# A fused attention layer: ternary passes, a layer norm, a bias row and a weight gate at other places

## The chip, the cores and the metric

The kernel runs on all 8 cores of one Trainium2 chip. Each core computes 4096 of the 32768 tokens by itself; no core waits for another. The metric is the device time of one execution in microseconds (us), which is that of the slowest core. Each core has TensorE (PE, matrix products into PSUM), VectorE (DVE), ScalarE (ACT), GpSimd (POOL) and SyncE (SP). In this kernel SP issues nearly all DMAs and POOL issues those of the four attention weights; the DMA engines themselves, 16 of them, are shared by both.

## The reference

The input x has 2 sequences of 16384 tokens with 1024 features. A layer norm gives xn; the output is x plus a local attention of xn (16 heads of 64, each token sees itself and three tokens on either side) plus a ternary linear layer of xn.

```python
xn = (x - mean) / sqrt(var + eps)
q, k, v = xn @ w_q + b_q, xn @ w_k + b_k, xn @ w_v + b_v       # 16 heads of 64
scores = einsum('bhsd,bhskd->bhsk', q, k_win) / 8               # 7 neighbours, -inf outside
out = einsum('bhsk,bhskd->bhsd', softmax(scores), v_win)
attn = out.reshape(b, s, h) @ w_o + b_o
scale = max(mean(abs(weight)), 1e-5)
w_ternary = clip(round(weight / scale), -1, 1)
x = x + attn + einsum('bsi,oi->bso', xn, w_ternary * scale)
```

## The kernel before

The core's tokens come as 33 input tiles of 128 rows (number r). Attention goes by 34 windows (number i, or n) of 122 queries against 128 keys; four windows make a block (b) for which queries and keys are projected together. The output goes by 32 tiles of 128 rows (t).

Every instruction is written by hand into one list for each engine; nothing is reordered later. `q.do` appends an instruction, `q.dma` a DMA and `q.need` a wait, so the order of the calls in the program is the order on each engine, on SP too. An engine that waits holds all that follows in its list.

The start, ahead of the loop: SP loads input tiles 0 to 4, POOL loads wq; the first tiles are normalised and transposed on PE. Then SP loads tiles 5 to 7, POOL the first half of wk (columns 0 to 511, in two DMAs, called parts), and SP the eight blocks of the ternary layer's weight (`wf_load`, 512 KB each). These lie in buffers that have other uses later: blocks 0 to 3 in xr, 4 and 5 in xnt2 (the place of block 2's transposed inputs), 6 in et, 7 in att. After `q.need("gpsimd", ("wf", 4))`, line 599, POOL loads the second half of wk, then wv and wo, each in two halves of two parts. PE projects the queries of blocks 0 and 1 and the keys of block 0; DVE sums the absolute weights, and the scale follows.

A ternary pass (`wf_tern`, lines 545 and 548) is two DVE instructions that make one block of 128 rows ternary. The eight passes, numbered 0 to 7, take the blocks 6, 7, 4, 5, 0, 1, 2, 3; brow serves them as scratch. Before the change they stand at six places: 0 to 5 ahead of the loop, 6 and 7 within its step 0.

For a window and each half of the heads (hf 0 and 1) the chain is: `scores` on PE (line 364, into p_s, shared by all), `mask_max` on DVE (mask addition 379, which frees p_s for the next scores, and maximum 386), `exps` on ACT (394), `weights` on DVE (reciprocal 401, product 407, gives en), `e_transpose` as a transposing DMA by SP (413, gives et), `att_v` on PE (424) and `att_evict` on ACT (441). `weights` of the next window on the same half also waits until et has landed. `v_job` (336) and `v_evict` (349) give the window's values.

The loop's step s works on window n = s + 1 up to its weights, and on window s from `att_v` on. The output of tile t comes in the step in which its last window is ready (tile 0 in step 1): `f_proj` (463, ternary) and `o_proj` (478) add up in p_f, `out_add` (495) on DVE adds `xr`, which is the input plus the bias row, added on POOL (`xr_bias`, 490). The bias row `brow` is b_o, loaded by SP (763), plus b_v through w_o (`bias_half`, 16 matmuls of line 556 in two halves, additions 561 on DVE). In the first four steps, layer norms for block 2 run as well: `stats` (214), `rstd` on ACT, `normalise` (235), and a transposing DMA by SP (254) into xnt2; SP loads tile r + 3 behind it (207). Input tile 7 is wanted in xnt2 too. From step 4 on, the steps also project the next block's queries and keys.

Of the kernel before, what the change touches and what calls it, by code (L numbers as in the profile page):

```python
# [21 lines left out]
BW = 4  # L22
# [26 lines left out]
def first_tile(b):  # L49
    return BQ * b // KW  # L50


def last_tile(b):
    return (TQ * (BW * b + nwin(b)) + KW - TQ - 1) // KW
# [43 lines left out]
def build_program():  # L98
# [17 lines left out]
    with contextlib.ExitStack() as st:  # L116
# [449 lines left out]
        def bias_row():  # L566
            bias_half(0)
            bias_half(1)
# [30 lines left out]
        q.need("gpsimd", ("wf", 4))  # L599
# [30 lines left out]
        def some_terns(lo, hi):  # L630
            for j, k in terns[lo:hi]:
                wf_tern(j, k)
# [7 lines left out]
        some_terns(2, 4)  # L640
# [5 lines left out]
        weights(0, 0)  # L646
# [3 lines left out]
        some_terns(4, 6)  # L650
# [9 lines left out]
        e_transpose(0, 0)  # L660
        e_transpose(0, 1)


        def stats_of_step(s):

            b = 2 + s // BW
            r = first_tile(b) + 1 + s % BW if b < NB else NL
            return r if b < NB and r <= last_tile(b) else None

        def layer_norm_step(s):  # L670
            b, r = 2 + s // BW, stats_of_step(s)
            if r is not None:
                normalise(r)
                if s % BW == 0:
                    xn_by_dma(b, r - 1)
                xn_by_dma(b, r)
                if r + NX < NL:
                    x_load(r + NX)
# [7 lines left out]
        for s in range(NW):  # L686
# [17 lines left out]
            if n < NW:  # L704
                scores(n, 0)
                mask_max(n, 0)
                if s == 0:
                    some_terns(6, 7)
                if s == 1:
                    layer_norm_step(0)  # L710
                    stats(stats_of_step(1))
                    rstd(stats_of_step(1))
# [6 lines left out]
                if s == 0:  # L719
                    k_job(1, 7, "scalar")  # L720
                if not qk:
                    output_step(s)
# [8 lines left out]
            if after is not None and s >= 1:  # L731
                stats(after)
# [9 lines left out]
            if s == 0:  # L742
                some_terns(7, 8)
# [12 lines left out]
            if after is not None and s >= 1:  # L756
                rstd(after)
# [3 lines left out]
            if s == 0:  # L761
                q.need("sync", "wft")
                q.dma("sync", "bo", lambda e: e.dma_start(brow[:, :], bo_h[:, :]), "bo")
                for k in range(3):
                    xr_load(k)
            if t == 0:
                bias_row()
                xr_bias(0)
# [91 lines left out]
```

How the kernel before makes its waits and increments, by code:

```python
        def run(e, items):  # L784
            for f, sem, n in items:
                if f is None:
                    e.wait_ge(sems[sem], n)
                elif sem is None:
                    f(e)
                else:
                    f(e).then_inc(sems[sem], n)
```

## Time and profile before

| | before |
|---|---|
| time, median of 3 runs | 677.96 us (674.39 to 679.91) |
| the profiled execution | 677.06 us |
| its span, slowest core (core 3) | 675.5 us |
| spans of the 8 cores | 666.8 to 675.5 us |
| PE busy | 636.6 us, 94% |
| DVE busy | 435.9 us, 65% |
| ACT busy | 374.3 us, 55% |
| POOL busy | 87.6 us, 13% |
| DMA moved, mean rate over the span | 91.19 MB, 135 GB/s |

The profile shows one execution, on its slowest core. Its time is counted from the start of the program on the device to its end; the span is counted from the first to the last instruction of a core, so that the execution's own time is 1.56 us above the span. A timeline row has the start in us from the span's start, the duration of the merged instructions in us, the engine, the line, what is written from what, and in brackets how long the engine was idle before and what ended the wait. The granted clock is the share of full speed that TensorE was given in a stretch.

### The profile page before, as it was taken

The numbers are of one execution on the slowest core, as the hardware profiler recorded it, in microseconds if no ns is written. First come the engines' busy times: TensorE is split into PE (matmuls) and PEld (weight loads), VectorE is DVE, ScalarE is ACT, GpSimd is POOL, SyncE is SP. The second block draws the span as 40 slices with busy tenths as digits, with TensorE's granted clock in tenths as the row PEclk, the third lists the DMA queues.
The fourth block names the chain that finished last, engine by engine and source line by source line (L and its number), as shares of the span: only waits on it lengthen the run. The fifth ranks groups of instructions, "written<-read, shape, count | busy, mean of one in ns | idle before, by whom it ended". The sixth has DMA issues, their size and how long they took to land.

```text
span 675.5 us, 11728 instructions; the slowest of 8 cores (666.8 to 675.5 us)
## 1 busy us (share of the span) xinstructions
PE 636.6 (94%) x3906; PEld 297.3 (44%) x3906; DVE 435.9 (65%) x535; ACT 374.3 (55%) x1418; POOL 87.6 (13%) x52
## 2 busy tenths in 40 slices
PE   1888996799999999999999999999999999999997
PEld 1343443344444444444444444444444444455544
DVE  6247766986676666676656666667666755566663
ACT  3454565655555555656555555555656555565573
POOL 1004000421111001111111110111011111111110
PEclk9999897999999999999999999999999999999999
DMA  9999988687455654546552665544463433333533
GB/s 194 205 222 250 158 108 194 155 216 154 126 141 141 157 141 128 98 122 115 133 140 79 156 141 141 141 98 130 109 131 89 100 80 95 93 96 103 145 82 94
DMA packets 130091, 91.19 MB, mean 135 GB/s; under 512 B 107888, under 2 KB 116464, under 8 KB 130032
## 3 DMA queue, kind: packets, MB, share of 16 engines
q1 hardware_dynamic: 121584, 82.05, 48.4%
q0 software_dynamic: 8448, 8.39, 8.9%
q8 instruction: 32, 0.52, 0.3%
q14 instruction: 27, 0.22, 0.1%
HBM read 55.82 MB, written 16.78 MB: 107 GB/s over the span
## 4 chain that ended last, share of the span: by engine, by line
PE 78%; DMA 10%; ACT 4%; DVE 3%; issue 3%; POOL 1%; SPq 0%; DVEq 0%; ACTq 0%; POOLq 0%
PE p_p L311 15%; PE p_p L336 15%; PE p_f L463 14%; PE p_f L478 14%; PE p_p L293 13%; DMA wk_b<-wk 3%; ACT sm L394 3%; PE p_a L424 3%; PE p_s L364 3%; DMA wq_b<-wq 2%; DMA x<-x 2%; DMA xnt<-wft 2%; DMA et<-en 1%; DVE sm L379 1%; DVE en L407 1%
## 5 line engine op out<-in xcount | busy, mean ns | idle before, releaser
L394 ACT ACTIVATE sm<-sm,nmx 122x128 f32<-122x128 f32 x544 | 210.7, 392 | 18.6 <-DVE nmx L386 18.6
L490 POOL TENSOR_TENSOR xr<-xr,brow 128x1024 f32<-128x1024 f32 x32 | 75.4, 2358 | 510.5 <-DMA xr<-x 445.9
L311 PE MATMUL p_p<-xnt,wk_b 128*128 128x494 bf16 (+1 forms) x576 | 124.9, 364 | 3.7 <-DMA wk_b<-wk 3.7
L293 PE MATMUL p_p<-xnt,wq_b 128*128 128x488 bf16 (+1 forms) x576 | 123.6, 362 | 4.9 <-DMA wq_b<-wq 2.4
L336 PE MATMUL p_p<-wv_b,xnt 128*128 128x512 bf16 x544 | 123.5, 380 | 1.5 <-DVE brow L561 1.5
L301 ACT ACTIVATE qt<-p_p,bq 128x488 bf16<-128x488 f32 (+1 forms) x72 | 46.0, 639 | 130.5 <-PE p_p L293 130.5
L463 PE MATMUL p_f<-wft_b,xnt 128*128 128x512 bf16 x496 | 114.1, 384 | 2.1 <-DVE xr L495 2.1
L478 PE MATMUL p_f<-wo_b,att 128*128 128x512 bf16 x496 | 113.0, 379 | 0.5 <-ACT att L441 0.3
L394 ACT ACTIVATION_READ_ACCUMULATOR sm<-sm,nmx 122x1 f32 x544 | 104.6, 192 | 0.0
L379 DVE TENSOR_TENSOR sm<-p_s,mk_sb 122x1024 f32<-122x1024 f32 x68 | 82.9, 1219 | 32.7 <-PE p_s L364 32.7
L349 ACT CAST v<-p_p 128x512 bf16<-128x512 f32 x68 | 39.0, 575 | 100.4 <-PE p_p L336 100.4
L407 DVE TENSOR_TENSOR en<-sm,rec 122x1024 bf16<-122x1024 f32 x68 | 83.6, 1229 | 12.1 <-DVE rec L401 11.9
L386 DVE TENSOR_REDUCE nmx<-sm 122x8 f32<-122x1024 f32 x68 | 83.0, 1220 | 7.0
L322 DVE TENSOR_SCALAR kt<-p_p,bias_sb 128x494 bf16<-128x494 f32 (+1 forms) x56 | 38.4, 687 | 71.9 <-PE p_p L311 71.9
L293 PEld LDWEIGHTS p_p<-xnt,wq_b 128*128 128x128 bf16 x576 | 55.8, 99 | 63.6 <-issue 9.2
L311 PEld LDWEIGHTS p_p<-xnt,wk_b 128*128 128x128 bf16 x576 | 56.1, 99 | 61.8 <-issue 7.5
L336 PEld LDWEIGHTS p_p<-wv_b,xnt 128*128 128x128 bf16 x544 | 50.4, 98 | 61.6 <-issue 1.9
L463 PEld LDWEIGHTS p_f<-wft_b,xnt 128*128 128x128 bf16 x496 | 46.5, 99 | 57.4 <-issue 4.7
L478 PEld LDWEIGHTS p_f<-wo_b,att 128*128 128x128 bf16 x496 | 45.0, 97 | 56.2 <-issue 5.3
L401 DVE RECIPROCAL rec<-den 122x8 f32<-122x8 f32 x68 | 13.1, 193 | 68.2 <-ACT sm L394 68.2
L441 ACT ACTIVATE att<-p_a,wab 128x488 bf16<-128x488 f32 (+16 forms) x98 | 48.9, 531 | 6.4 <-PE p_a L424 6.2
L214 DVE BATCH_NORM_STATS2 bst<-x 128x6 f32<-128x512 f32 x62 | 39.6, 681 | 3.0 <-DMA x<-x 2.8
(62 smaller groups left out, 279.6 us busy)
## 6 DMA issues: line engine op xcount, KB each, us to landing
xr<-x SPq DMA_DIRECT2D x32, 512.0 KB, 4.6
x<-x SPq DMA_DIRECT2D x31, 512.0 KB, 4.4
out<-xr SPq DMA_DIRECT2D x31, 512.0 KB, 3.3
wq_b<-wq POOLq DMA_DIRECT2D x4, 512.0 KB, 14.8
wk_b<-wk POOLq DMA_DIRECT2D x4, 512.0 KB, 11.4
xr<-wft SPq DMA_DIRECT2D x4, 512.0 KB, 8.5
wv_b<-wv POOLq DMA_DIRECT2D x4, 512.0 KB, 21.1
wo_b<-wo POOLq DMA_DIRECT2D x4, 512.0 KB, 32.6
```

Source lines behind the costliest of these rows:

```text
L293: q.do("tensor", lambda e, k=k: e.matmul(bank[:, 0:m], w_b["wq"][:, k * H + 128 * c:k * H + 128 * c + 128], rows_of(b, k, BQ * b + 3, m), ...
L301: q.do("scalar", lambda e: e.activation(qt[b % 2][:, c * BQ:c * BQ + m], bank[:, 0:m], AF.Identity, bias=bq8[:, c:c + 1], scale=0.125), (" ...
L311: q.do("tensor", lambda e, k=k: e.matmul(bank[:, 0:m], w_b["wk"][:, k * H + 128 * c:k * H + 128 * c + 128], rows_of(b, k, BQ * b, m), star ...
L336: q.do("tensor", lambda e, k=k: e.matmul(bank, rows_of(b, k, TQ * i, KW), w_b["wv"][:, k * H + 512 * jh:k * H + 512 * jh + 512], start=(k ...
L379: q.do("vector", lambda e: e.tensor_tensor(heads(sm[hf]), heads(p_s), mk[0:TQ, KW * mt:KW * mt + KW][:, None, :].broadcast_to([TQ, 8, KW]) ...
L386: q.do("vector", lambda e: e.tensor_reduce(nmx[hf][0:TQ, :], heads(sm[hf]), AX.X, ALU.max, negate=True), ("nmx", i, hf))
L394: q.do("scalar", lambda e, h=h: e.activation(sm[hf][0:TQ, KW * h:KW * h + KW], sm[hf][0:TQ, KW * h:KW * h + KW], AF.Exp, bias=nmx[hf][0:TQ ...
L407: q.do("vector", lambda e: e.tensor_tensor(heads(en[hf]), heads(sm[hf]), rec[hf][0:TQ, :][:, :, None].broadcast_to([TQ, 8, KW]), ALU.mult) ...
L441: q.do("scalar", lambda e, done=done, at=at, m=m: e.activation(att[:, :].rearrange("p (c n) -> p c n", c=8, n=AR)[:, 4 * hf:4 * hf + 4, at ...
L463: q.do("tensor", lambda e, k=k, col=col, n=n, acc=acc: e.matmul(acc, rows_of(b, k, KW * t + 3, KW), w_b["wft"][:, k * H + col:k * H + col ...
L478: q.do("tensor", lambda e, k=k, col=col, n=n, acc=acc, lo=lo: e.matmul(acc, att[:, lo:lo + KW], w_b["wo"][:, k * H + col:k * H + col + n], ...
L490: q.do("gpsimd", lambda e: e.tensor_tensor(xr[t % NR][:, :], xr[t % NR][:, :], brow[:, :], ALU.add), ("xrb", t))
```

## The change

- POOL's gate for the second half of wk, wv and wo is ternary weight block 2 instead of 4.
- All ternary passes stand ahead of the loop: pass 4 with passes 2 and 3, and 5 to 7 after window 0's second mask. Window 0's first `weights` move behind that mask.
- `layer_norm_step(0)`, which is normalise(8), the transposing DMAs of input tiles 7 and 8 and the load of tile 11, moves from step 1 to a place ahead of the loop, in front of passes 5 to 7. The statistics of tile 9 go to step 0 of the loop.
- The load of bo and the first three loads of xr move from the end of step 0 to a place between the two transposes of window 0's weights.
- The two bias halves move from the end of step 1, ahead of `o_proj(0)`, to its front, after window 2's values.

The diff, without the two functions that move up unchanged:

```diff
-        def bias_row():
-            bias_half(0)
-            bias_half(1)
...
-        q.need("gpsimd", ("wf", 4))
+        q.need("gpsimd", ("wf", 2))
...
         mask_max(0, 0)
         some_terns(1, 2)
         stats(8)
-        some_terns(2, 4)
+        some_terns(2, 5)
         k_job(1, 1, "scalar")
...
         rstd(8)
-        weights(0, 0)
         k_job(1, 2, "scalar")
         scores(0, 1)
         mask_max(0, 1)
-        some_terns(4, 6)
+        weights(0, 0)
+        layer_norm_step(0)
+        some_terns(5, 8)
...
         k_job(1, 6, "scalar")
         e_transpose(0, 0)
+
+        q.need("sync", "wft")
+        q.dma("sync", "bo", lambda e: e.dma_start(brow[:, :], bo_h[:, :]), "bo")
+        for k in range(3):
+            xr_load(k)
         e_transpose(0, 1)
...
                 scores(n, 0)
                 mask_max(n, 0)
-                if s == 0:
-                    some_terns(6, 7)
-                if s == 1:
-                    layer_norm_step(0)
-                    stats(stats_of_step(1))
-                    rstd(stats_of_step(1))
                 v_job(n, 0)
...
                 if s == 0:
                     k_job(1, 7, "scalar")
+                if s == 1:
+                    bias_half(0)
+                    bias_half(1)
...
-            if after is not None and s >= 1:
+            if after is not None:
                 stats(after)
...
-            if s == 0:
-                some_terns(7, 8)
...
-            if after is not None and s >= 1:
+            if after is not None:
                 rstd(after)
             if n < NW:
                 weights(n, 1)
                 e_transpose(n, 1)
-            if s == 0:
-                q.need("sync", "wft")
-                q.dma("sync", "bo", lambda e: e.dma_start(brow[:, :], bo_h[:, :]), "bo")
-                for k in range(3):
-                    xr_load(k)
             if t == 0:
-                bias_row()
                 xr_bias(0)
```

DVE, from pass 6 to the first mask of window 2, before (sm0, en0 belong to the first half of the heads, sm1, en1 to the second; brow<-xr2 and brow<-xr3 begin passes 6 and 7; rows 3 and 4 are window 1's second mask, and the weights are window 1's):

```order
L545 TENSOR_SCALAR brow<-xr2,wab 128x1024
L548 SCALAR_TENSOR_TENSOR wft_b<-xr2,wab,brow 128x1024 [waits s_vector]
L379 TENSOR_TENSOR sm1<-p_s,mk_sb 122x1024 [waits s_tensor]
L386 TENSOR_REDUCE nmx1<-sm1 122x8 [waits s_vector]
L401 RECIPROCAL rec0<-den0 122x8 [waits s_scalar]
L407 TENSOR_TENSOR en0<-sm0,rec0 122x1024 [waits s_vector,s_te0]
L545 TENSOR_SCALAR brow<-xr3,wab 128x1024
L548 SCALAR_TENSOR_TENSOR wft_b<-xr3,wab,brow 128x1024 [waits s_vector]
L401 RECIPROCAL rec1<-den1 122x8 [waits s_scalar]
L407 TENSOR_TENSOR en1<-sm1,rec1 122x1024 [waits s_vector,s_te1]
L379 TENSOR_TENSOR sm0<-p_s,mk_sb 122x1024 [waits s_tensor]
L386 TENSOR_REDUCE nmx0<-sm0 122x8 [waits s_vector]
```

DVE, from the end of window 0's second mask, after the change (passes 5 to 7 are brow<-xr1, xr2 and xr3; xn0<-x2 is normalise(8)):

```order
L401 RECIPROCAL rec0<-den0 122x8 [waits s_scalar]
L407 TENSOR_TENSOR en0<-sm0,rec0 122x1024 [waits s_vector]
L235 TENSOR_SCALAR xn0<-x2,mv0 128x1024 [waits s_scalar]
L545 TENSOR_SCALAR brow<-xr1,wab 128x1024
L548 SCALAR_TENSOR_TENSOR wft_b<-xr1,wab,brow 128x1024 [waits s_vector]
L545 TENSOR_SCALAR brow<-xr2,wab 128x1024
L548 SCALAR_TENSOR_TENSOR wft_b<-xr2,wab,brow 128x1024 [waits s_vector]
L545 TENSOR_SCALAR brow<-xr3,wab 128x1024
L548 SCALAR_TENSOR_TENSOR wft_b<-xr3,wab,brow 128x1024 [waits s_vector]
L401 RECIPROCAL rec1<-den1 122x8 [waits s_scalar]
L407 TENSOR_TENSOR en1<-sm1,rec1 122x1024 [waits s_vector]
```

In the changed kernel window 0's first weights and normalise(8) come ahead of the last three passes, and window 0's second weights behind them; between window 1's weights no pass is left, as the rows that follow show, which stand behind window 1's two masks, and where bst1<-x0 is the statistics of tile 9:

```order
L214 BN_STATS bst1<-x0 128x6 [waits s_x4]
L214 BN_STATS bst1<-x0 128x6
L219 BN_AGGR mv1<-bst1 128x2 [waits s_vector]
L401 RECIPROCAL rec0<-den0 122x8 [waits s_scalar]
L407 TENSOR_TENSOR en0<-sm0,rec0 122x1024 [waits s_vector,s_te0]
L401 RECIPROCAL rec1<-den1 122x8 [waits s_scalar]
L407 TENSOR_TENSOR en1<-sm1,rec1 122x1024 [waits s_vector,s_te1]
L379 TENSOR_TENSOR sm0<-p_s,mk_sb 122x1024 [waits s_tensor]
L386 TENSOR_REDUCE nmx0<-sm0 122x8 [waits s_vector]
```

SP, behind the loads of input tiles 8 to 10, before (et<-en0 and et<-en1 are the transposes of the two halves; xnt2<-xn1 and xnt2<-xn0 those of input tiles 7 and 8; x2<-x after them loads tile 11):

```order
L413 DMA_TRANSPOSE et<-en0 128x8x128 [waits s_vector]
L413 DMA_TRANSPOSE et<-en1 128x8x128 [waits s_vector]
L413 DMA_TRANSPOSE et<-en0 128x8x128 [waits s_vector,s_tensor]
L413 DMA_TRANSPOSE et<-en1 128x8x128 [waits s_vector,s_tensor]
L763 DMA brow<-bo 128x1024
L485 DMA xr0<-x 128x1024
L485 DMA xr1<-x 128x1024
L485 DMA xr2<-x 128x1024
L254 DMA_TRANSPOSE xnt2<-xn1 128x8x128
L254 DMA_TRANSPOSE xnt2<-xn0 128x8x128 [waits s_vector]
L207 DMA x2<-x 128x1024
```

SP at the same place, after the change:

```order
L254 DMA_TRANSPOSE xnt2<-xn1 128x8x128 [waits s_vector]
L254 DMA_TRANSPOSE xnt2<-xn0 128x8x128 [waits s_vector]
L207 DMA x2<-x 128x1024
L413 DMA_TRANSPOSE et<-en0 128x8x128
L676 DMA brow<-bo 128x1024 [waits s_vector]
L485 DMA xr0<-x 128x1024
L485 DMA xr1<-x 128x1024
L485 DMA xr2<-x 128x1024
L413 DMA_TRANSPOSE et<-en1 128x8x128 [waits s_vector]
L413 DMA_TRANSPOSE et<-en0 128x8x128 [waits s_vector,s_tensor]
L413 DMA_TRANSPOSE et<-en1 128x8x128 [waits s_vector,s_tensor]
```

The transposes of input tiles 7 and 8 and the load of tile 11 now stand ahead of window 0's first transpose, and bo and three xr loads between its first and its second.

## Rows read from the trace of the kernel before

**Rows 1.** The page, its head.

```profile
span 675.5 us, 11728 instructions; the slowest of 8 cores (666.8 to 675.5 us)
```

**Rows 2.** Timeline of PE, core 3: start, duration, line, count, idle before.

```profile
68.19 11.04 PE L311 MATMUL p_p<-xnt,wk_b 128*128 128x494 bf16 x40 [3.70 <-DMA wk_b<-wk]
...
96.92 0.41 PE L424 MATMUL p_a<-et,v 128*64 128x122 bf16 x8 [0.92 <-ACT att L441]
...
97.59 3.63 PE L336 MATMUL p_p<-wv_b,xnt 128*128 128x512 bf16 x16
106.46 0.61 PE L364 MATMUL p_s<-kt,qt 64*128 64x128 bf16 x8 [5.25 <-DVE sm L379]
...
107.55 5.28 PE L463 MATMUL p_f<-wft_b,xnt 128*128 128x512 bf16 x16
...
128.29 3.61 PE L463 MATMUL p_f<-wft_b,xnt 128*128 128x512 bf16 x16 [1.94 <-DVE xr L495]
```

**Rows 3.** Slices of 1 us: length, busy of five engines, clock, DMA share, GB/s.

```profile
95.00:96.00 1.00, 1.00 (x18) 0.47 (x16) 0.22 (x1) 0.56 (x1) 0.00 (x0) 1.00 0.22 40
...
103.00:104.00 1.00, 0.00 (x0) 0.00 (x0) 0.83 (x3) 0.48 (x3) 0.00 (x0) 1.00 1.10 212
...
109.00:110.00 1.00, 1.00 (x4) 0.30 (x2) 0.56 (x1) 0.00 (x0) 0.00 (x0) 0.50 0.10 41
...
112.00:113.00 1.00, 1.00 (x12) 0.44 (x10) 0.67 (x1) 1.00 (x4) 0.00 (x0) 1.00 1.05 418
```

**Rows 4.** Timeline of DVE, core 3.

```profile
72.66 1.28 DVE L548 SCALAR_TENSOR_TENSOR wft_b<-xnt,wab,brow 128x1024 bf16<-128x1024 f32 x1
...
79.67 1.22 DVE L379 TENSOR_TENSOR sm<-p_s,mk_sb 122x1024 f32<-122x1024 f32 x1 [0.60 <-PE p_s L364]
...
82.14 0.74 DVE L545 TENSOR_SCALAR brow<-xr,wab 128x1024 bf16<-128x1024 f32 x1
...
101.47 0.74 DVE L545 TENSOR_SCALAR brow<-xr,wab 128x1024 bf16<-128x1024 f32 x1
...
103.58 0.20 DVE L401 RECIPROCAL rec<-den 122x8 f32<-122x8 f32 x1
...
105.10 1.22 DVE L379 TENSOR_TENSOR sm<-p_s,mk_sb 122x1024 f32<-122x1024 f32 x1
...
117.73 0.81 DVE L235 TENSOR_SCALAR xn<-x,mv 128x1024 bf16<-128x1024 f32 x1 [5.06 <-ACT att L441]
...
126.86 1.28 DVE L495 SCALAR_TENSOR_TENSOR xr<-p_f,wab,xr 128x1024 f32<-128x1024 f32 x1
```

**Rows 5.** Timeline of SP, core 3: start and duration of issuing.

```profile
88.34 1.26 SPq L413 DMA_TRANSPOSE et<-en  x1
...
106.58 0.56 SPq L763 DMA_DIRECT2D brow<-bo  x1
...
108.85 4.38 SPq L254 DMA_TRANSPOSE xnt<-xn  x1
```

**Rows 6.** DMAs issued at 79.1, 88.3, 102, 108.85 us: us to landing.

```profile
et<-en SPq DMA_TRANSPOSE x1, 13.3
...
et<-en SPq DMA_TRANSPOSE x1, 7.6
...
et<-en SPq DMA_TRANSPOSE x1, 3.1
...
xnt<-xn SPq DMA_TRANSPOSE x1, 8.8
```

**Rows 7.** Timeline of POOL, core 3.

```profile
52.41 0.74 POOL L172 DMA_DIRECT2D wk_b<-wk  x1 [20.76 <-DMA xnt<-wft]
```

**Rows 8.** The tile wk_b: time to landing of its four parts.

```profile
DMA to landing us min/median/max: 8.5/11.4/14.9
```

**Rows 9.** Timeline of ACT, core 3.

```profile
96.67 0.39 ACT L394 ACTIVATE sm<-sm,nmx 122x128 f32<-122x128 f32 x1
...
101.29 0.65 ACT L441 ACTIVATE att<-p_a,wab 128x488 bf16<-128x488 f32 x1
```

More of the change, by code:

```diff
@@ L564, in bias_half, with stats_of_step, layer_norm_step @@
             q.point["brow"] = q.point[("pev", n)]
-        def bias_row():
-            bias_half(0)
-            bias_half(1)
+        def stats_of_step(s):
+            b = 2 + s // BW
+            r = first_tile(b) + 1 + s % BW if b < NB else NL
+            return r if b < NB and r <= last_tile(b) else None
+        def layer_norm_step(s):
+            b, r = 2 + s // BW, stats_of_step(s)
+            if r is not None:
+                normalise(r)
+                if s % BW == 0:
+                    xn_by_dma(b, r - 1)
+                xn_by_dma(b, r)
+                if r + NX < NL:
+                    x_load(r + NX)
         x_load(0)
@@ L660, in build_program @@
         e_transpose(0, 0)
+        q.need("sync", "wft")
+        q.dma("sync", "bo", lambda e: e.dma_start(brow[:, :], bo_h[:, :]), "bo")
+        for k in range(3):
+            xr_load(k)
         e_transpose(0, 1)
[L664 to L678, printed above, removed]
         def output_step(s):
```

## The prediction

> **What bounds the kernel now.** I read the page's head first, then the PE, DVE, ACT, POOL and SP timelines of the start, then the landing times of single DMAs and the clock by slices. The slowest core's span is 675.5 us [rows 1]. The change touches the code up to the second step of the loop only, so what it is worth must show in the first 130 us. There TensorE (PE) stands still in three places of some length [rows 2]. It waits 3.70 us for the second half of wk, until 68.19. It ends window 2's value projection (16 matmuls from 97.59, some 3.6 us) at 101.2 and starts the next scores only at 106.46, 5.25 us later. It waits 1.94 us ahead of 128.29. After the long waits its clock is low: 0.50 granted in the slice of 109 us [rows 3], the 1.2 GHz level. The 40 matmuls from 68.19 take 11.04 us, where 40 at the pace of 16 in 3.61 would take 9.0 or a little less; the 16 from 107.55 take 5.28 against 3.61, so 1.7 us are lost there, and some 0.6 more in the 16 small ones from 106.46, whose first 8 take 0.61 against 0.40 [rows 2]. I take 2.3 us for a fall of the clock. After 1.94 us of waiting the matmuls run at full speed.
>
> The wait until 106.46 is for VectorE (DVE): the second half of window 1's weights stands behind the last ternary pass (101.47 to 103.58, 2.1 us), runs to 105.10, and only then comes the mask addition that frees p_s [rows 4]. Later DVE itself stands still for 5.06 us until 117.73 [rows 4]: normalise(9) waits until input 7's transpose has landed, which was issued at 108.85 behind bo (106.58) and three xr loads [rows 5] and landed 8.8 us later, at 117.65 [rows 6]. The row names ACT as what ended the wait; the wait is for several semaphores, and this landing fits to 0.1 us.
>
> **The key gate.** GpSimd issued the second half of wk at 52.41, when block 4 of the ternary weight had landed [rows 7]. Block 2 lands two blocks of 512 KB earlier; at the 418 GB/s of a stretch with loads alone [rows 3] that is 2.5 us, an estimate. But the longest of wk's parts needed 14.9 us to land [rows 8], where 1.25 us would move its 512 KB at that rate: the loads that SP had issued ahead keep the DMA engines busy, and an earlier start only changes who waits for whom. The same bytes have to pass before wk is complete, shortly ahead of 68.19. I take 0; the bounds are 0 and 2.5 + 2.3 (no fall of the clock) = 4.8 us at that place. The Trainium skill (DMA: Bandwidth & Descriptors, section "Anatomy of one DMA") fits a DMA as 2.0 us plus its bytes over 436 GB/s. By that fit 512 KB land after 3.2 us, wk would be there before PE asks, and the 4.8 us would be gained here; the 14.9 us of the trace do not agree with it.
>
> **The passes on DVE.** Nothing is added or dropped; eight ternary passes of 2.1 us stay eight. Pass 4 fills an idle place ahead of 79.67. From there, by [rows 4]: window 0's second mask and maximum take 2.47 (79.67 to 82.14); its first weights, 1.52 (as 103.58 to 105.10), come after them now, until 83.7; normalise(8) 0.81, until 84.5; passes 5 to 7 until 90.8; the second weights until 92.3 (88.3 before). Window 1's mask then starts at 92.3, and PE reaches window 1's second scores near 95.3 as before. The gain is real: no pass stands between window 1's two weights any more, and stats(9) lies in the wait for the exponentials.
>
> **SP's queue and the DMA ring.** This decides the sum. Before, the transposes et(0,0) and et(0,1) were alone on SP: issued at 79.1 and 88.34 [rows 5, 6], landed 13.3 and 7.6 us later [rows 6], at 92.4 and 95.9. They were slow because the wv and wo loads still ran; in the slice of 95 us the DMA share is down to 0.22 [rows 3]. A transpose alone lands in 3.1 us [rows 6]. After the change SP has ahead of et(0,0) input 7's transpose (free when pass 3 is done, 72.66 + 1.28 = 73.9 [rows 4]), input 8's (84.5) and the load of input 11; and between et(0,0) and et(0,1) it has bo, which waits for the last pass (90.8), and three xr loads. Priced by rows: input 7's transpose 73.9 + 13.3 = 87.2; input 8's follows it in the ring as et(0,1) followed et(0,0) and lands when the weights end, 95.9; input 11 is 512 KB at 418 GB/s, 1.25; et(0,0) is 256 KB at the 212 GB/s of the slice of 103 us, where a transpose runs alone [rows 3], 1.2, so 98.4; bo and xr 4 x 1.25 = 5.0; et(0,1) 1.2: 104.6. As the parts overlap a little I take **L = 104.0** for the landing of et(0,1). Bounds: 92.3 + 3.1 = 95.4 (the ring is free) and, issued near 93, 93 + 13.3 = 106.3 (as slow as et(0,0) was).
>
> Before, PE used et(0,0) straight after window 1's second scores and et(0,1) at 96.92 [rows 2]. Now it stands from some 95.7 to 104.0 but for one att_v, and the clock falls.
>
> **From L to the next common point.** PE does att_v and scores 0.67 (96.92 to 97.59), the values 3.6, the low clock 2.3, and the bias, 16 matmuls of the same form, 3.6: L + 10.2 [rows 2]; the bias now stands where the wait for DVE was. Scores and att_v again, 0.67: L + 10.9. ScalarE: eviction 0.65, twelve exponentials 4.62 (96.67 to 101.29 [rows 9]), eviction 0.65, four more 1.54: L + 18.4. DVE's brow additions, mask and normalise(9), whose transpose has long landed, lie beside this. Then DVE: weights 1.52, mask and maximum 2.47, out_add and start of f_proj(1) 1.43 (126.86 to 128.29 [rows 2, 4]): L + 23.8 = 127.8. Before it was 128.29. **Sum: 0.5 us less**, with break-even at L = 104.5. From f_proj(1) on both kernels issue the same.
>
> **The number.** The profiled execution took 677.06 us for its span of 675.5; the median shown, 677.96, is 0.9 above it. The span becomes 675.0, that execution 676.6, and on the median's scale 677.5. Spans reach from 666.8 to 675.5 [rows 1]; a core that did not stall at 68 can lose by the change, but the slowest decides.
>
> **Rivals.**
> 1. *The ring does not hold the et transposes back.* PE goes as before to 101.2, does the bias until 104.8, and waits 1.7 us for the mask addition (105.10 + 1.22 [rows 4]), too short for the clock to fall. From 106.46: scores and att_v 0.67, ScalarE 7.5, 0.5 for a maximum that now comes behind the brow additions, DVE 5.4: f_proj(1) at 120.5, 7.8 us earlier, 670.2. For it: the 3.1 us of a transpose alone. Against it: 13.3 beside the weights and 8.8 behind four loads [rows 6]. [...]
> 2. *The gate works*: the whole weight queue, wk to wo, moves up by 2.5 us. L becomes 101.5 and the sum 3.0 us less, 675.0. Against it stand the full engines.
> 3. *Slower: bo begins late.* After bo's issue at 106.58 [rows 5] the DMA share is 0.10 as late as the slice of 109 us [rows 3]; full speed comes about 3.4 us after the issue. I have hidden this behind et(0,0), which runs before it. If it is not hidden, L = 107.4, and the time grows by 2.9 us to 680.9. It decides from L = 104.5 on, and passes 1% only beyond L = 111.3.
>
> **Chances.** Forecast (L between 101 and 107) 0.60; rival 1 0.12; rival 2 0.13; rival 3 0.15. The range 670.5 to 682 leaves out about half of rival 1 and a third of rival 3. About 1% (6.8 us) is what a measurement of this kernel can tell from no change: faster by more 0.13, within 0.83, slower by more 0.04.
>
> **What would show it.** In the changed kernel: wk is complete within 0.5 us of the old time although issued 2.5 us earlier (else rival 2); et(0,1) issued near 93 and landed near 104, with PE waiting some 7 us for a DMA there; no wait for DVE's mask near 106, and none of 5 us ahead of normalise(9); f_proj(1) near 127.8. I am wrong if et(0,1) lands before 100 or after 108, or if a core that was not the slowest loses enough to become the last.

## The result, and the profile after

| | before | changed |
|---|---|---|
| time, median of 20 runs each | 677.42 us | 680.05 us |
| ratio to before | | 1.0046, 95% interval 1.0035 to 1.0057 |
| the profiled execution | 677.06 us | 680.29 us |
| its span, slowest core | 675.5 us, core 3 [rows 1] | 678.7 us, core 7 |
| spans of the 8 cores | 666.8 to 675.5 us | 674.6 to 678.7 us |
| DVE, ACT, POOL busy | 435.9, 374.3, 87.6 us | 437.9, 374.5, 89.2 us |

The change costs 0.46%, some 3.1 us. I had forecast 0.5 us less. The time lies in the range and within 1% of no change, but the sign was wrong, and the interval excludes no change. Some executions, of either kernel, ran in a slower state at a lower granted clock: the medians of this document count them, the ratios and the counts of executions leave them out. The cores' spans in the changed kernel:

```profile
core 3: 676.5 us, clock 0.992
...
core 7: 678.7 us, clock 0.987
die 0 (median of its cores): 675.9 us, clock 0.989
die 1 (median of its cores): 676.7 us, clock 0.987
```

Before, both dies had a median of 671.4 us. So between these two executions the typical core lost about 5 us, core 3 lost 1.0, and core 7 rose from 671.0 to 678.7. The kernel is as slow as its slowest core, so only 3.2 us of this show. Which core that is changes from one execution to the next: in 18 executions of the changed kernel seven of the eight were the slowest at least once, and in 31 of the kernel before all eight were, core 3 in two of them. Core 3 is not a slow core; it drew the long waits in the execution that was profiled.

PE on core 7, changed kernel (answers to [rows 2]; the same columns):

```profile
67.70 9.87 PE L311 MATMUL p_p<-xnt,wk_b 128*128 128x494 bf16 x40 [3.50 <-DMA wk_b<-wk]
...
98.21 0.62 PE L424 MATMUL p_a<-et,v 128*64 128x122 bf16 x8 [4.19 <-DMA et<-en]
106.08 0.61 PE L424 MATMUL p_a<-et,v 128*64 128x122 bf16 x8 [7.25 <-DMA et<-en]
...
107.17 5.74 PE L336 MATMUL p_p<-wv_b,xnt 128*128 128x512 bf16 x16
...
116.30 0.40 PE L364 MATMUL p_s<-kt,qt 64*128 64x128 bf16 x8
...
130.73 3.61 PE L463 MATMUL p_f<-wft_b,xnt 128*128 128x512 bf16 x16 [1.18 <-DVE xr L495]
...
144.06 0.40 PE L424 MATMUL p_a<-et,v 128*64 128x122 bf16 x8 [1.61 <-DMA et<-en]
```

PE on core 3, the core of the prediction, changed kernel:

```profile
67.44 8.49 PE L311 MATMUL p_p<-xnt,wk_b 128*128 128x494 bf16 x40 [2.55 <-DMA wk_b<-wk]
...
104.90 0.62 PE L424 MATMUL p_a<-et,v 128*64 128x122 bf16 x8 [6.29 <-DMA et<-en]
...
106.00 4.50 PE L336 MATMUL p_p<-wv_b,xnt 128*128 128x512 bf16 x16
...
128.31 3.61 PE L463 MATMUL p_f<-wft_b,xnt 128*128 128x512 bf16 x16 [1.15 <-DVE xr L495]
```

The wait of 5.25 us for DVE's mask at 106.46 [rows 2] is gone. In its place PE waits for the two transposes of window 0's weights, 4.2 and 7.3 us on core 7; the second wait is between 6.3 and 7.9 us on every core. The clock falls at the end of the first, as slices of 1 us on core 7 show (columns as in [rows 3]):

```profile
97.00:98.00 1.00, 0.00 (x0) 0.00 (x0) 0.90 (x3) 0.00 (x0) 0.00 (x0) 0.92 1.02 334
98.00:99.00 1.00, 0.62 (x8) 0.42 (x8) 0.19 (x1) 0.08 (x1) 0.00 (x0) 0.50 0.99 377
...
105.00:106.00 1.00, 0.00 (x0) 0.00 (x0) 0.00 (x0) 0.00 (x0) 0.00 (x0) 0.50 0.31 65
```

The granted clock is 1.00 (2.4 GHz) in the slices before 97 us and 0.50 (1.2 GHz) when either wait ends. At 105 us all five engines stand still: nothing but the transpose is waited for. SP on core 7 (answers to [rows 5]: start, duration of issuing):

```profile
73.75 10.89 SPq L254 DMA_TRANSPOSE xnt<-xn  x2
84.70 0.56 SPq L207 DMA_DIRECT2D x<-x  x1
85.31 7.38 SPq L413 DMA_TRANSPOSE et<-en  x1
92.79 0.52 SPq L676 DMA_DIRECT2D brow<-bo  x1
93.35 1.67 SPq L485 DMA_DIRECT2D xr<-x  x3
```

And the time from issue to landing, on core 7, of what SP issued at 73.75 (input 7's transpose), 85.31 (et(0,0)), 92.79 (bo) and about 95.1 (et(0,1)) (answers to [rows 6]):

```profile
xnt<-xn SPq DMA_TRANSPOSE x1, 14.3
...
et<-en SPq DMA_TRANSPOSE x1, 12.8
...
brow<-bo SPq DMA_DIRECT2D x1, 512.0 KB, 6.2
...
et<-en SPq DMA_TRANSPOSE x1, 10.7
```

So et(0,0) landed at 98.1 and et(0,1) at 105.8; PE's two waits end there. The issue of et(0,0) alone held SP for 7.38 us (4.6 to 7.9 us on the eight cores), where et(0,0) had taken 1.94 on core 3 before, and et(0,1) 1.26 [rows 5]. bo goes out directly behind it on every core: on core 7 at 92.79, though the last pass, for which bo also waits, had ended at 88.89. DVE and POOL on core 7 further on (answers to [rows 4, 7]):

```profile
119.53 0.81 DVE L235 TENSOR_SCALAR xn<-x,mv 128x1024 bf16<-128x1024 f32 x1
...
122.11 1.53 DVE L407 TENSOR_TENSOR en<-sm,rec 122x1024 bf16<-122x1024 f32 x1 [0.17 <-DVE rec L401]
124.61 0.20 DVE L401 RECIPROCAL rec<-den 122x8 f32<-122x8 f32 x1 [0.97 <-ACT sm L394]
124.99 1.95 DVE L407 TENSOR_TENSOR en<-sm,rec 122x1024 bf16<-122x1024 f32 x1 [0.17 <-DVE rec L401]
```

```profile
117.31 8.54 POOL L490 TENSOR_TENSOR xr<-xr,brow 128x1024 f32<-128x1024 f32 x3 [61.19 <-DVE brow L561]
```

The stall of 5.06 us ahead of normalise(9) [rows 4] is gone, as forecast. But both products (en) of window 2 take longer than elsewhere, 1.53 and 1.95 us, and POOL's three additions of the bias row lie over them. Before, these additions came after the products (POOL from 124.41, both products of 1.23 us done by 123.1).

### The profile page after: what moved, and what is told of

It is laid out like the page before. It is cut to its first block, busy times and chain, and to the rows that moved or that the text cites. A ratio compares the mean times of both kernels' runs of the same rounds, so it can differ in the third digit from the quotient of the medians.

```text
span 678.7 us, 11731 instructions; the slowest of 8 cores (674.6 to 678.7 us)
## 1 busy us (share of the span) xinstructions
PE 635.4 (94%) x3906; PEld 297.1 (44%) x3906; DVE 437.9 (65%) x535; ACT 374.5 (55%) x1418; POOL 89.2 (13%) x52
## 4 chain that ended last, share of the span: by engine, by line
PE 77%; DMA 11%; ACT 5%; DVE 2%; issue 2%; SPq 2%; POOL 0%; DVEq 0%; ACTq 0%; POOLq 0%
PE p_p L336 16%; PE p_f L478 14%; PE p_p L311 14%; PE p_f L463 14%; PE p_p L293 13%; ACT sm L394 4%; DMA wk_b<-wk 4%; PE p_a L424 3%; PE p_s L364 3%; DMA x<-x 2%; DMA et<-en 2%; DMA wq_b<-wq 2%; DMA xr<-wft 1%; SPq L413 1%; DVE sm L379 1%
## 5 line engine op out<-in xcount | busy, mean ns | idle before, releaser
L490 POOL TENSOR_TENSOR xr<-xr,brow 128x1024 f32<-128x1024 f32 x32 | 77.0, 2408 | 515.8 <-DMA xr<-x 454.6
L336 PE MATMUL p_p<-wv_b,xnt 128*128 128x512 bf16 x544 | 125.4, 384 | 0.0
L463 PE MATMUL p_f<-wft_b,xnt 128*128 128x512 bf16 x496 | 112.4, 380 | 1.3 <-DVE xr L495 1.3
L407 DVE TENSOR_TENSOR en<-sm,rec 122x1024 bf16<-122x1024 f32 x68 | 85.5, 1257 | 12.0 <-DVE rec L401 11.8
```

The source lines that it names most:

```text
L336: q.do("tensor", lambda e, k=k: e.matmul(bank, rows_of(b, k, TQ * i, KW), w_b["wv"][:, k * H + 512 * jh:k * H + 512 * jh + 512], start=(k ...
L407: q.do("vector", lambda e: e.tensor_tensor(heads(en[hf]), heads(sm[hf]), rec[hf][0:TQ, :][:, :, None].broadcast_to([TQ, 8, KW]), ALU.mult) ...
L463: q.do("tensor", lambda e, k=k, col=col, n=n, acc=acc: e.matmul(acc, rows_of(b, k, KW * t + 3, KW), w_b["wft"][:, k * H + col:k * H + col ...
L490: q.do("gpsimd", lambda e: e.tensor_tensor(xr[t % NR][:, :], xr[t % NR][:, :], brow[:, :], ALU.add), ("xrb", t))
```

## The experiments

Theory: SP's order costs the time. The transposes of inputs 7 and 8 in front of et(0,0), and bo with three xr loads in front of et(0,1), make PE wait in window 1, and every core does. Rivals: the earlier gate crowds the DMA engines; the passes or the bias at their new places cost; the weights that POOL loads slow the transposes whatever SP's order is. What two smaller parts of the change cost by themselves, window 0's first weights behind its second mask and the statistics of tile 9 in the first step, no run shows. Ratios below are to the kernel before, whose runs on the same chip each group shares. The diffs are against the changed kernel unless they say otherwise.

### The gate back

```diff
-        q.need("gpsimd", ("wf", 2))
+        q.need("gpsimd", ("wf", 4))
```

> The changed kernel with POOL's gate for the second half of wk, wv and wo back on ternary weight block 4. Ring theory (the loss comes from et(0,1) landing near 106 us behind bo, three xr loads and the inputs' transposes on SP's queue): the gate moves nothing, wk's second half is complete at the same time within 0.5 us and the time stays within 1 us of the changed kernel, some 680 us. Gate theory, helpful: wk comes 2.5 us later and the time grows by about 2.5 us to 682.5. Gate theory, harmful (the earlier weights push back the ternary blocks and stretch the stretch in which transposes are slow): the time falls by 2 to 3 us to about 677.5.

Measured: 680.07 us, ratio 1.0044 (1.0027 to 1.0061). POOL issues the second half of wk at 51.58 on the slowest core (0), and PE waits for wk as long as with the early gate:

```profile
67.89 10.18 PE L311 MATMUL p_p<-xnt,wk_b 128*128 128x494 bf16 x40 [3.17 <-DMA wk_b<-wk]
```

The gate is worth nothing, as forecast; it neither gains nor does the harm. With the early gate PE waits for wk on seven of eight cores (2.0 to 4.1 us, until 66.4 to 67.7); in this run also on seven (1.2 to 4.0, until 65.8 to 68.0), and in the kernel before on six (0.7 to 3.7, until 66.3 to 68.2). The wait ends at the same time with either gate. The DMA share of the slices from 64 to 68 us is 0.95 to 1.26 in all three (cores 0, 3 and 7), so the engines are full there whenever the load is issued.

### SP's order: bo and xr behind, the input transposes behind, both

```diff
         e_transpose(0, 0)
-        (bo, three xr loads)
         e_transpose(0, 1)
+        (bo, three xr loads)
```

> The changed kernel with the loads of bo and the first three of xr behind both transposes of window 0 on SP's queue instead of between them. Ring theory: et(0,1) no longer waits for four loads of 512 KB, which at 418 GB/s are 5.0 us, so it lands near 100.5 instead of 106; PE's second wait for it shrinks from 7.25 us to about 2, and the time falls by about 5 us to 675. DVE theory (the loss is in the order of window 0's weights behind the mask and normalise(8), not in the ring): PE still waits and the time stays near 680. Bounds: 673 if the clock does not fall any more either, 680.

Measured: 676.03 us, ratio 0.9976 (0.996 to 0.9992), 4.0 us less than with the gate back in the same group. The slowest core was core 4; PE there:

```profile
99.47 0.62 PE L424 MATMUL p_a<-et,v 128*64 128x122 bf16 x8 [6.45 <-DMA et<-en]
101.00 0.62 PE L424 MATMUL p_a<-et,v 128*64 128x122 bf16 x8 [0.91 <-ACT att L441]
```

The second wait is gone: et(0,1) is there when ScalarE has evicted the first half (0.91 us). The first wait, behind the transposes of inputs 7 and 8, stays at 6.45 us.

In the next run bo and xr stay where the change put them, and the transposes of inputs 7 and 8 and the load of input 11 go behind et(0,1):

```diff
-        layer_norm_step(0)
+        normalise(8)
...
         e_transpose(0, 1)
+        xn_by_dma(2, 7)
+        xn_by_dma(2, 8)
+        x_load(11)
```

> The changed kernel with normalise(8) where it is on DVE, but the transposes of input tiles 7 and 8 and the load of tile 11 behind both transposes of window 0 on SP; bo and the xr loads stay between et(0,0) and et(0,1). Ring theory: et(0,0) is out near 82 and lands near 95 instead of 98, bo goes out right behind the last pass, and et(0,1) has only the four loads ahead, so it lands near 102 instead of 106: 3 to 4 us less than the changed kernel, 676.5. DVE theory: no change, 680.

Measured: 676.98 us, ratio 0.9985 (0.9967 to 1.0004), 3.1 us less. PE on core 7:

```profile
93.33 0.40 PE L424 MATMUL p_a<-et,v 128*64 128x122 bf16 x8 [0.86 <-DMA et<-en]
102.65 0.62 PE L424 MATMUL p_a<-et,v 128*64 128x122 bf16 x8 [8.91 <-DMA et<-en]
```

Now the first wait is small, 0.86 us here and 0.2 to 2.6 on the eight cores, and the second is the longer, 6.4 to 8.9. Both together (input transposes, input 11, bo and xr, in this order, behind et(0,1)):

> Both moves together: on SP et(0,0), et(0,1), then the transposes of input tiles 7 and 8, the load of tile 11, then bo and three xr loads; DVE's order, the bias row's place and the gate as in the changed kernel. Ring theory: et(0,0) lands near 94 and et(0,1) near 97, when the weights have ended; the sum from the landing on is 24 us, so f_proj(1) starts near 121 to 122 instead of 130.7, and the time is 8 us below the changed kernel, about 672 (rival 1 of the prediction). DVE theory: 680. If bo, now behind everything, lands too late for the brow additions (after 108), the gain is cut by up to 3 us.

Measured: 675.86 us, ratio 0.9978 (0.9963 to 0.9994); 4.2 us less, and not the sum of the two. PE on core 5:

```profile
96.55 0.40 PE L424 MATMUL p_a<-et,v 128*64 128x122 bf16 x8 [0.91 <-ACT att L441]
...
112.15 0.62 PE L424 MATMUL p_a<-et,v 128*64 128x122 bf16 x8 [5.42 <-DMA et<-en]
```

Window 0's transposes are waited for by at most 2.4 us, but all seven transfers (two transposes, input 11, bo, three xr) now stand in front of et(1,0), and PE waits 5.42 us for that one here, 1.6 to 5.4 on the eight cores. The loss lies in SP's order, and it can be pushed from one window to the next: this much of the theory is shown. It also prices my rival 1. That time, 670.2 us, assumed that nothing else takes the place of the wait; here the transfers that I let vanish land ahead of the next window.

### The wo loads late

```diff
-        weight_load("wo", 0)
-        weight_load("wo", 1)
...
         e_transpose(0, 1)
+        q.need("gpsimd", ("et", 0, 1))
+        weight_load("wo", 0)
+        weight_load("wo", 1)
```

> The changed kernel with only the wo loads moved: POOL issues them when et(0,1) has landed. This measures the disputed cost, a transpose beside the weight loads. If the weights are what makes a transpose slow (13.3 us against 3.1 alone), then input tile 8's transpose, issued at about 82 after wv has ended, lands within 4 us, et(0,0) lands near 90 instead of 98, and et(0,1) near 98, held only by bo and xr, which wait for the last pass. If transposes are slow by themselves in this place (other cores, the input loads), they still land near 98 and 106. The time itself gets worse or stays, since wo then lands some 13 us after et(0,1) and the bias row waits for it: 680 to 685.

Measured, a single run: 688.17 us. Only its landings bear on the question; its time is longer because PE later waits 5.67 and 2.81 us for wo. From issue to landing on core 5, of input 7's transpose (75.04), input 8's, et(0,0) (87.37) and et(0,1) (95.06):

```profile
xnt<-xn SPq DMA_TRANSPOSE x1, 7.1
...
xnt<-xn SPq DMA_TRANSPOSE x1, 3.0
...
et<-en SPq DMA_TRANSPOSE x1, 4.9
...
et<-en SPq DMA_TRANSPOSE x1, 8.1
```

Without the wo loads beside them (wv still lands until about 80) the first three need 7.1, 3.0 and 4.9 us (14.3 and 12.8 for the first and third in the changed kernel), and PE does not wait for et(0,0). Still et(0,1) takes 8.1 us, and PE waits 6.38 us for it until 103.42. The issue of et(0,0) holds SP for 1.23 us here and not 7.38. So the first of the two waits needs two things together, the input transposes ahead of et(0,0) and the wo loads beside them: it goes or nearly goes when either is taken away (this run, and the one with the input transposes behind). The second is due to the four loads of 512 KB ahead of et(0,1): it stays here, and goes when they stand behind. That transposes and POOL's loads share the engines agrees with the Trainium skill (DMA: Bandwidth & Descriptors, section "Queues, rings and completion order"): each DMA engine goes round the queues that have work, a packet at a time. Here the same transposes in the same place land in 14.3 and 12.8 us with the wo loads beside them and in 7.1 and 4.9 without, 2 to 2.6 times as long.

### The bias back ahead of o_proj(0)

```diff
-                if s == 1:
-                    bias_half(0)
-                    bias_half(1)
...
             if t == 0:
+                bias_half(0)
+                bias_half(1)
                 xr_bias(0)
```

> The changed kernel with the two bias halves back ahead of o_proj(0), all else as changed. The prediction's chain has the bias inside a place where PE would wait anyway; from the landing of et(0,1) on PE is then free 3.6 us earlier but window 2's second scores wait for the mask addition (near 111.9), so only about 2.5 us come back there, and the bias costs 3.6 later, with the brow additions late on DVE: 0 to 3 us more than the changed kernel, 681. If the new place of the bias is what hurts, the time falls by 1 to 3 us to 678.

Measured: 681.14 us, ratio 1.0026 (1.0012 to 1.004). PE on core 2:

```profile
109.13 0.62 PE L424 MATMUL p_a<-et,v 128*64 128x122 bf16 x8 [8.37 <-DMA et<-en]
...
131.37 3.63 PE L463 MATMUL p_f<-wft_b,xnt 128*128 128x512 bf16 x16
```

From et(0,1)'s arrival to f_proj(1) it is 22.2 us here with the bias at the old place, 22.0 to 23.1 on the eight cores, and 23.4 to 25.2 on those of the changed kernel (24.65 on core 7). At the new place the 16 matmuls stand between that arrival and window 2's scores, on the path, where the sum counts them too (3.6 us of L + 10.2). By f_proj(2) the lead is 1.2 us (35.9 from the arrival against 37.1, means of eight cores). The ratio is 0.2% below the changed kernel's, but the two intervals overlap: the old place is not worse, and may be better by some 1.4 us. By itself it does not explain the 3.1 us.

### The passes alone, on the kernel before

Against the kernel before:

```diff
-        some_terns(2, 4)
+        some_terns(2, 6)
...
         mask_max(0, 1)
-        some_terns(4, 6)
+        some_terns(6, 8)
...
-                if s == 0:
-                    some_terns(6, 7)
...
-            if s == 0:
-                some_terns(7, 8)
```

> The kernel before with only the ternary passes moved: passes 4 and 5 behind pass 3, 6 and 7 behind window 0's second mask; window 0's first weights, the layer norm, SP's order, the gate and the bias row stay as before. By the prediction's step on DVE the gain is real: no pass stands between window 1's two weights, the mask addition that PE waits for comes 2 us earlier, and as the wait of 5.25 us was the longest ahead of a fall of the clock, up to 2.3 us more: 673.5 to 676 against 677.5. If DVE's passes hide somewhere anyway: 677.5.

Measured: 680.48 us, ratio 1.003 (1.0014 to 1.0045): slower. DVE on core 4:

```profile
83.85 1.22 DVE L379 TENSOR_TENSOR sm<-p_s,mk_sb 122x1024 f32<-122x1024 f32 x1
...
107.31 0.20 DVE L401 RECIPROCAL rec<-den 122x8 f32<-122x8 f32 x1 [2.03 <-ACT sm L394]
...
108.83 1.22 DVE L379 TENSOR_TENSOR sm<-p_s,mk_sb 122x1024 f32<-122x1024 f32 x1
```

and PE:

```profile
88.28 3.27 PE L336 MATMUL p_p<-wv_b,xnt 128*128 128x512 bf16 x8 [3.86 <-ACT kt L325]
...
110.20 0.61 PE L364 MATMUL p_s<-kt,qt 64*128 64x128 bf16 x8 [5.25 <-DVE sm L379]
```

No pass stands between window 1's two weights, and PE waits 5.25 us for the mask all the same, as in [rows 2]; on the eight cores it is 4.3 to 5.25. DVE now stands still for 2.03 us ahead of the second reciprocal, until ScalarE has done the last exponential; the pass of 2.1 us had filled that gap. The pass was named as the cause of a wait of which ScalarE was the cause. And at their new place passes 4 and 5 hold up window 0's second mask until 83.85; ScalarE's exponentials wait for that, its key evictions stand behind them, and PE waits 3.86 us more at 88.28. That wait stands on five of the eight cores (0.7 to 3.9 us), and not on the three that had waited 3.6 to 4.5 us for wk earlier in that execution. Whether it is the whole of the loss is not shown.

### A version that spreads the transfers

The passes as in the run just told, window 0's first weights at their old place, gate and bias as changed. SP: et(0,0), et(0,1), bo, the transposes of inputs 7 and 8, xr0; and behind window 1's transposes input 11, xr1, xr2. Against the changed kernel:

```diff
-        some_terns(2, 5)
+        some_terns(2, 6)
...
         rstd(8)
+        weights(0, 0)
...
         mask_max(0, 1)
-        weights(0, 0)
-        layer_norm_step(0)
-        some_terns(5, 8)
+        some_terns(6, 8)
+        normalise(8)
...
         e_transpose(0, 0)
-        (bo, three xr loads)
         e_transpose(0, 1)
+        (bo)
+        xn_by_dma(2, 7)
+        xn_by_dma(2, 8)
+        xr_load(0)
...
                 e_transpose(n, 1)
+            if s == 0:
+                x_load(11)
+                xr_load(1)
+                xr_load(2)
```

> A version that keeps what the change does for DVE and takes its cost off SP: all ternary passes ahead of the loop, but window 0's first weights where they were before the change; on SP et(0,0), et(0,1), bo, the transposes of input tiles 7 and 8 and one xr load, and only behind window 1's two transposes the load of tile 11 and two more xr loads; bias row as in the changed kernel. Theory that the queue decides: the wait neither stands at et(0,1) (as in the changed kernel) nor moves to et(1,0) (as when everything was put behind et(0,1), where PE waited 5.42 us there); f_proj(1) starts near 121 where the changed kernel has 130.7 and the one with both moves 126.7, and the time is 671 to 672. If what is left over is no queue but DVE or ScalarE, it stays near the 675.9 of that run.

Measured: 674.48 us, ratio 0.9946 (0.9925 to 0.9967): faster than both, and short of the 671 to 672 expected. On core 1 no wait for window 0's or 1's transposes is above 0.92 us. But DVE and POOL there:

```profile
112.88 3.01 DVE L407 TENSOR_TENSOR en<-sm,rec 122x1024 bf16<-122x1024 f32 x1 [0.17 <-DVE rec L401]
...
116.17 3.01 DVE L407 TENSOR_TENSOR en<-sm,rec 122x1024 bf16<-122x1024 f32 x1 [0.17 <-DVE rec L401]
```

```profile
112.46 5.64 POOL L490 TENSOR_TENSOR xr<-xr,brow 128x1024 f32<-128x1024 f32 x2 [2.02 <-DMA xr<-x]
```

The two products take 3.01 us each and not 1.23, beside two of POOL's additions, which take 2.35 and 3.33 us, where one alone takes 2.36 (108.08, same core). The runs of the next section test that.

### POOL's additions later

In the spread version, one wait ahead of the addition for xr1, until window 2's second product is done:

```diff
         def xr_bias(t):
             q.need("gpsimd", ("xr", t), "brow")
+            if t == 1:
+                q.need("gpsimd", ("en", 2, 1))
```

> The spread version with one wait more: POOL starts the second addition of the bias row to xr (xr1) only when window 2's second product en is done. In the spread version POOL's additions of xr1 and xr2 (5.64 us from 112.46) lie beside DVE's two products, which take 3.01 us each instead of 1.23, and the mask addition and f_proj(1) follow DVE there. Theory (POOL's additions hold DVE's products back): both products take 1.23 again, f_proj(1) starts about 3 us earlier than 122.98, and the time falls by 1 to 3 us (some of it is given back, as the next transposes are waited for 2.5 us already), ratio 0.990 to 0.993. Rival (the products are slow for another reason, a transfer in flight for instance): they still take 3.0, and the time stays at the spread version's ratio, 0.9946.

Measured: 670.56 us, ratio 0.9911 (0.9895 to 0.9926). DVE and POOL on core 2:

```profile
112.88 1.23 DVE L407 TENSOR_TENSOR en<-sm,rec 122x1024 bf16<-122x1024 f32 x1 [0.17 <-DVE rec L401]
...
115.92 1.23 DVE L407 TENSOR_TENSOR en<-sm,rec 122x1024 bf16<-122x1024 f32 x1 [0.17 <-DVE rec L401]
```

```profile
117.30 4.68 POOL L492 TENSOR_TENSOR xr<-xr,brow 128x1024 f32<-128x1024 f32 x2 [6.86 <-DVE en L407]
```

The products start at the same times or earlier and take 1.23 us again; POOL's additions are back at 2.34 each; f_proj(1) starts at 120.95 (122.98 in the spread version). So POOL's additions had held the products. By the Trainium skill (SBUF — State Buffer, section "Who interferes with whom") an instruction of VectorE with two inputs in SBUF contends with one of GpSimd that reads SBUF, since its second input comes through the read interface that both share. The rows agree: in the spread version each product ends 1.08 us after an addition ends (114.81, and 115.89; 118.10, and 119.18), and the second addition, 3.33 us, is 1 us longer than one alone, as if each had waited for the other.

The same wait in the changed kernel, ahead of its first addition (`t == 0`):

> The changed kernel with the same wait, ahead of POOL's first addition (xr0): POOL works from about 126 on instead of 117.3. If POOL's additions cost the chain of the changed kernel the 0.30 and 0.72 us that its products take above 1.23, f_proj(1) comes about 1.0 us earlier and the time falls by 0.5 to 1.0 us, ratio 1.003 to 1.004 where the changed kernel had 1.0046. If out_add(0) now waits for POOL, nothing is gained or 0.5 us lost. If the products are slow for another reason, they stay at 1.5 and 1.95 us.

Measured: 680.7 us, ratio 1.0057 (1.0041 to 1.0073): nothing gained. On core 2 both products take 1.23 us again, and the way from et(0,1)'s arrival to f_proj(1) is 24.2 us, no shorter than on several cores of the changed kernel. At the next transpose it has

```profile
143.20 0.40 PE L424 MATMUL p_a<-et,v 128*64 128x122 bf16 x8 [2.36 <-DMA et<-en]
143.76 5.09 PE L463 MATMUL p_f<-wft_b,xnt 128*128 128x512 bf16 x15 [0.16 <-issue]
```

That wait is 2.36 us where the changed kernel had 1.61, and the clock is low behind it: 5.09 us for 15 matmuls, against 3.6 for 16 at full speed. On the mean of the eight cores the way to f_proj(1) is 23.9 us here and 24.4 in the changed kernel, and the way to f_proj(2) is 37.1 in both: what is gained up to f_proj(1) is given back by the next step. So in the changed kernel the stretched products are not what sets the time.

Last, the spread version with the late addition and with pass 5 behind window 0's second mask, as in the changed kernel:

```diff
-        some_terns(2, 6)
+        some_terns(2, 5)
...
-        some_terns(6, 8)
+        some_terns(5, 8)
```

> The spread version with the late addition and with pass 5 behind window 0's second mask again, as in the changed kernel (passes 2 to 4 ahead of it, 5 to 7 behind). In the spread version six passes stand ahead of window 0's weights, and PE waits 1.58 us for a key eviction behind ScalarE's exponentials at 84.3. If that wait is on the path, the time falls by 0.5 to 1.5 us below the spread version with the late addition. If the end is set by window 1's second mask and the et transposes, or the passes that move delay window 0's second weights by 2.0 us, nothing changes or up to 1 us is lost.

Measured: 669.18 us, ratio 0.9887 (0.9871 to 0.9903), 7.3 us below the kernel before in the same group. It is the lowest ratio, but its interval overlaps that of the run before it, so that pass 5 is worth anything at this place is not shown by the time. PE on core 7 starts f_proj(1) at

```profile
120.41 3.61 PE L463 MATMUL p_f<-wft_b,xnt 128*128 128x512 bf16 x16 [0.45 <-DVE xr L497]
```

and no longer waits for a key eviction near 84 us. This core had waited 3.27 us for wk first, and its f_proj(1) is 7.9 us earlier than on core 3 before, which had waited 3.70 [rows 2].

## Why the prediction was wrong

**The step that failed first is "The number".** I worked the sum out for core 3 and let its end stand for the kernel's: "a core that did not stall at 68 can lose by the change, but the slowest decides". On core 3 the sum was nearly right: et(0,1) came at 104.9 (104.0 forecast), and f_proj(1) started at 128.31 (127.8 forecast, 128.29 before). But before the change f_proj(1) starts between 119.98 and 128.29 on the eight cores, and core 3 is 2.8 us behind the next (125.46). The change gives the transposes' wait to every core: now it starts between 127.77 and 130.73, and the 127.8 of my sum is what the earliest of eight reached. L itself lies between 102.9 and 106.1. One value of L, however right for a middle core, is not the largest of eight, and the kernel takes that one. Set against a middle core of before (f_proj(1) near 124.7), the same 127.8 is a loss of 3.1 us. The executions agree that nearly every core pays: the mean span of eight cores rises from 672.6 (31 executions before) to 676.0 (11 with the gate back, of the same group), and the slowest from 676.0 to 678.7.

On core 3 itself the nearness was in part luck: the low clock cost 1.2 us there and not the 2.3 of the sum (values in 4.50 us, 5.74 on core 7), which made up for an L that came 0.9 late and for some 0.7 more behind it, as much as the second product took longer. Nor did core 3 gain as forecast: its span rose by 1.0 us, 0.4 of it by f_proj(2), behind a wait of 1.32 us for the transpose (0.94 before).

**"SP's queue and the DMA ring", L.** 104.0 forecast, 106.1 on core 7: +2.1 us. et(0,0) was right: 98.4 forecast, 98.1 measured. The failed term is what comes behind it, "bo and xr 4 x 1.25 = 5.0; et(0,1) 1.2", 6.2 us with an overlap that I granted on top; it was 7.7 (98.1 to 105.8). Two things were missing: SP could issue bo only at 92.79 and not at 90.8, since issuing et(0,0) held it for 7.38 us (the sum has no term for the time that SP's issuing takes, put at nothing without a reason, though [rows 5] show 1.26 and 4.38); and I priced a load at the rate of loads alone, 418 GB/s, where bo landed at 99.0 and the three xr loads 7.0, 8.9 and 9.6 us after issues between 93.35 and 94.5, the last at about 104: some 1.7 us each behind bo, not 1.25. The bound of 106.3 held. Rival 3, in which bo begins late, came nearest: 107.4 and 680.9 against 106.1 and 680.05; its reason, the 3.4 us before full speed, is not what the trace shows, SP held by a transpose is.

**"From L to the next common point".** 23.8 us forecast, 24.65 measured on core 7 (106.08 to 130.73): +0.85, in the middle of the eight cores. Up to window 2's second scores it fits (10.2 forecast; they start at 116.30). Most of the rest is the second product, 1.95 us where I had 1.23 (part of the 1.52 for weights), beside POOL's additions. The sum does not name POOL there: its additions wait for the bias row, and the change brings that row 7 us earlier, on top of the products. That this product lies on the path is read from core 7's rows alone; the run that moved the additions away in this kernel was not faster. The low clock cost 2.4 us on this core, for 2.3 priced; by the prediction's own rows it is 2.1, as 0.61 for 0.40 twice makes 0.4 in the small matmuls and not 0.6.

**Behind the common point.** "From f_proj(1) on both kernels issue the same" is true of the order and was not of the time: the next wait for a transpose was 1.61 us (0.94 before, at 140.95), +0.7 to 0.8. Together: -0.5 + 2.1 + 0.85 + 0.75 = +3.2, the difference of the spans.

**"The passes on DVE".** "The gain is real: no pass stands between window 1's two weights any more" is false: with the pass gone the last exponentials on ScalarE end the same wait of 5.25 us, as the run with the passes alone shows. It had no number in the sum.

**Rival 1.** That 1.7 us of waiting is "too short for the clock to fall" rests on core 3's wait of 1.94 us. On core 1 of the kernel before, 16 matmuls behind a wait of 1.93 us take 5.30 us (f_proj(1) at 124.98), at a granted clock of 0.50 from 126 to 128. So it is not general.

**"The key gate".** 0 us, right (ratio 1.0044 without it, 1.0046 with it). wk was complete 0.75 us earlier on core 3 (67.44), a little outside the 0.5 that I had named. That lies within the spread of the cores: on core 7 it was 1.4 us later (67.70, 66.32 before).

Of the marks that I had set, et(0,1) near 104 (102.9 to 106.1), a wait of some 7 us, no wait for the mask near 106 and none ahead of normalise(9) came true. f_proj(1) near 127.8 came true on the earliest cores only. The one that I had named as my error came true as well: cores that were not the slowest lost enough to become the last.

## What to carry to other kernels

Where the cores' spans differ, a change that gives every core the same new wait must be priced for the worst of them, not for the core that was last before: work the sum out on several cores and take the largest. Transfers that are moved forward in one queue delay what an engine waits for behind them: put the short one that is waited for first, and spread the rest over the steps that follow, since a heap of them behind it only moves the wait to the next window. Before you credit work that you take from ahead of a wait, look what else would have ended that wait at nearly the same time.

## What was not expected of the hardware

- POOL's addition of two f32 tiles in SBUF stretched DVE's product of two tiles in SBUF from 1.23 to 3.01 us (spread version), and the second of the two additions took 3.33 us, where one alone takes 2.36; moved apart, both were back. The mask addition (379), with one input in PSUM, kept its 1.2 us beside them (at 115.28 on core 0 of the changed kernel, POOL from 115.51).
- Issuing et(0,0), in the same place of SP's list, held SP for 7.38 us with the wo loads in flight (changed kernel) and for 1.23 us without them (the wo loads late); what follows in the list starts that much later.
- That transpose of 256 KB landed after 12.8 us beside the wo loads and after 4.9 us without them; behind four loads of 512 KB one took 8.1 us without them.
- A wait of 1.9 us left the clock of PE as it was on core 3 of the kernel before (3.61 us for 16 matmuls) and was followed by a granted clock of 0.50 on core 1 (5.30 us).
